# Two attention blocks, a bottleneck and a spectral layer on eight cores: whole tiles in the MLPs, one joined spectrum, a bank of its own for the last transposes

## The chip, the cores and the metric

The kernel runs on the 8 cores of one Trainium2 chip. Each core takes one 16 x 16 image of the batch of eight and does all of its work alone; nothing is exchanged. The metric is the device time of the slowest core in microseconds (us). Each core has five engines with instruction queues of their own: TensorE (PE, matrix products), VectorE (DVE), ScalarE (ACT), GpSimd (POOL) and SyncE (SP, here only DMA issues). They meet through semaphores.

## The reference, cut to what matters

The image is 256 tokens of 192 channels, in float32. Four layers follow one another:

```
x = L0(x)   # layer norm; qkv; attention in windows of 14 x 14 (padded), 12 heads of 16,
            # with relative positions; projection; x += ; layer norm; x += gelu(n @ w1 + b1) @ w2 + b2 (192 -> 768 -> 192)
x = L1(x)   # h = layer norm(x) @ W1 + b1 (192 -> 12); h = h * sigmoid(1.702 h); x += h @ W2 + b2 (12 -> 192)
x = L2(x)   # f = rfft2(x), 144 modes, 8 blocks of 24 channels
            # o1 = relu(f (complex) @ w1 + b1); o2 = o1 (complex) @ w2 + b2
            # x += irfft2(softshrink(o2, 0.01))
x = L3(x)   # as L0
```

## The kernel before, in words

**Layout.** Tokens lie in two tiles of 128 partitions (TILES = 2), the residual `x_res` is [128, 2, 192]. Every product needs the channels on the partitions, so a layer norm (class `Norm`, L209) does statistics on DVE (`moments_dve`), a square root on ACT (`std_act`) or a power on POOL (`rstd_pool`), the scaling on DVE (`normalise_dve`), two transposes on PE for each tile (`transposes_pe`), and then ACT saves one half of the channels and DVE the other, with gain and bias (`save_act`, `save_dve`), into `xnT`. Each product in float32 shows as two matmul instructions in the trace, a transpose as one.

**Order.** The order of work is written out by hand, for each engine one queue (the functions `_` from L1154 on): L0's front, attention and MLP, then `bottleneck()` (L1), `fourier()` (L2), then L3's three parts. PSUM has 8 banks, and every stage names its banks by number. Where PE would stand idle, `keep_warm(n, bank)` (L189) multiplies a tile of zeros n times.

**Front** (`front_pe`, L445). Both tiles are transposed and saved, then the three products (two for queries, one for keys) run over all 256 tokens. ACT loads the table of the exponential after its two saves (L893), then copies the products out. The relative positions (L469) wait for both copies of the queries and for the 8 loads of `rel_pos`, all issued by SP.

**Attention** (`attention_pe`, L643) goes over 16 units in 8 pairs. For each unit: scores (L535), maxima on DVE (L768), exponentials on ACT (L929), transposes of the probabilities (L572), a copy of them to SBUF (`save_pt`, L377, ACT or DVE), outputs (L598, L613, L627). The transposes of even units write bank 4, those of odd units bank 6, so unit u waits until unit u-2 has been copied (L566).

**MLP** (`mlp_pe`, L683). The second layer norm is pipelined by tile: tile 0 is normalised, transposed and saved before tile 1, whose reciprocal root is taken by POOL. The first four steps (`STEPS`, L62) are products of one tile, the other four of both. ACT loads the table of Gelu ahead of its first save of `xnT` (L947).

**Bottleneck** (L975): norm, product to 12 hidden values with channels on partitions ([12, 256], L1003), sigmoid on ACT with a scaled bias, a gate on DVE (L1029), product back (L1008), and DVE adds it to `x_res` (L1034) after it has added the output bias there (L1027).

**Fourier** (L1040): `x_res` times the Fourier matrix (L1081, both halves c of the channels, two tiles each) gives `[96, 288]`, real and imaginary parts side by side; ACT copies it; a complex product (`mix`, three matmuls) and a relu with bias on ACT, once for real and once for imaginary parts (L1113); a second `mix`, again two bias additions on ACT (L1119); DVE clips (L1127) and subtracts (L1130); PE transposes (L1094); DVE copies; the inverse matrix (L1101); DVE adds to `x_res` and takes the moments for L3. Three zero products stand ahead of each group of transposes.

## Time and profile before

| | us |
|---|---|
| median of 3 runs (124.49 to 125.02) | 124.98 |
| profiled execution, device time | 124.08 |
| its span, slowest core (all cores 122.0 to 122.3) | 122.3 |
| PE busy, with the zero products | 113.3 |
| ACT, DVE, POOL busy | 75.6, 66.5, 39.6 |

PE, PEld, DVE, ACT and POOL are the engines, PEld is the weight load of PE; SPq is SP's queue. L12 is line 12 of the kernel before. "Idle before" is the time that an engine stood before an instruction or a run of them, with what ended it. All rows below are of core 7, the slowest.

### The profile page before, as it was taken

How to read it: one execution, taken by the hardware profiler on the slowest of the kernel's cores; microseconds unless marked ns; L12 is line 12 of the kernel's file. 1: busy time of each engine (PE TensorE's matmuls, PEld its weight loads, DVE VectorE, ACT ScalarE, POOL GpSimd, SP SyncE). 2: the span in 40 equal slices, each digit the busy share in tenths (PEclk: the TensorE clock that was granted, in tenths of full speed). 3: DMA queues.
4: the chain of work that ended last, by engine and by line, in shares of the span. 5: the costliest groups of instructions: out<-in, count | busy, mean ns of one | idle time of the engine just before them, and what ended most of it. 6: DMA issues, size and time to landing. Idle time of an engine off the chain costs nothing.

```text
span 122.3 us, 3392 instructions; the slowest of 8 cores (122.0 to 122.3 us)
## 1 busy us (share of the span) xinstructions
PE 113.3 (93%) x1320; PEld 92.7 (76%) x1320; DVE 66.5 (54%) x180; ACT 75.6 (62%) x238; POOL 39.6 (32%) x105
## 2 busy tenths in 40 slices
PE   6999999899999689998999999999999999968991
PEld 6977997575768579894778998898766576857980
DVE  5655377789764730078403482527878885563011
ACT  4187299999775644443546018829999976575330
POOL 8699705034510187038400003550105251010000
PEclk9999999999999999999999999999999999999999
DMA  3627789200068921279000000000000000000001
GB/s 93 114 43 125 169 160 217 79 5 0 10 113 145 255 78 22 41 169 279 10 0 0 5 0 0 0 5 0 3 0 5 0 5 3 5 0 0 0 0 64
DMA packets 6691, 6.80 MB, mean 56 GB/s; under 512 B 722, under 2 KB 5970, under 8 KB 6676
## 3 DMA queue, kind: packets, MB, share of 16 engines
q1 hardware_dynamic: 6532, 6.49, 23.9%
q8 instruction: 10, 0.16, 0.5%
q10 hardware_dynamic: 144, 0.10, 0.3%
q14 instruction: 5, 0.04, 0.1%
HBM read 6.39 MB, written 0.20 MB: 54 GB/s over the span
## 4 chain that ended last, share of the span: by engine, by line
PE 57%; ACT 17%; SPq 6%; DVE 6%; DMA 6%; issue 3%; POOL 2%; ACTq 0%; POOLq 0%
PE ps L705 9%; ACT probs L929 8%; PE ps L572 7%; SPq L197 6%; PE ps L695 6%; DMA vectors_along_channels<-in_along 6%; PE ps L192 5%; PE ps L598 4%; PE ps L535 4%; PE ps L457 2%; PE ps L552 2%; ACT L202 2%; PE ps L636 2%; PE ps L1101 2%; PE ps L1081 2%
## 5 line engine op out<-in xcount | busy, mean ns | idle before, releaser
L929 ACT ACTIVATE probs<-ps,neg_max 112x196 f32<-112x196 f32 (+1 forms) x64 | 26.7, 454 | 0.5 <-DVE neg_max L768 0.5
L192 PE MATMUL ps<-idle_operand 128*128 128x128 f32 x122 | 18.7, 304 | 1.0 <-DVE idle_operand L1260 1.0
L768 DVE TENSOR_REDUCE neg_max<-ps 112x2 f32<-112x392 f32 (+1 forms) x32 | 16.7, 560 | 4.6 <-PE ps L535 3.3
L192 PEld LDWEIGHTS ps<-idle_operand 128*128 128x128 f32 x122 | 17.2, 217 | 1.7 <-DVE idle_operand L1260 1.0
L572 PE MATMUL ps<-constants_and_vectors,probs 112*98 112x112 f32 (+1 forms) x128 | 17.0, 268 | 0.5 <-ACT probsT L377 0.5
L572 PEld LDWEIGHTS ps<-constants_and_vectors,probs 112*98 112x98 f32 (+1 forms) x128 | 12.1, 127 | 5.1 <-issue 3.5
L929 ACT ACTIVATION_READ_ACCUMULATOR probs<-ps,neg_max 112x1 f32 (+1 forms) x64 | 15.1, 236 | 0.0
L705 PE MATMUL ps<-xnT,L_w 96*128 96x128 f32 (+1 forms) x64 | 13.1, 332 | 1.9 <-ACT xnT L266 1.9
L952 ACT ACTIVATE hT<-ps,constants_and_vectors 128x128 f32<-128x128 f32 (+1 forms) x16 | 6.7, 421 | 10.8 <-PE ps L705 10.6
L705 PEld LDWEIGHTS ps<-xnT,L_w 96*128 96x128 f32 x64 | 10.0, 190 | 3.2 <-ACT xnT L266 2.8
L202 ACT ACT_TABLE_LOAD x9 | 11.5, 1283 | 1.3 <-PEq L1341 1.2
L377 DVE COPY probsT<-ps 98x448 f32<-98x448 f32 (+1 forms) x16 | 9.9, 632 | 1.4 <-PE ps L572 1.4
L535 PE MATMUL ps<-k_pair,q_pair 64*112 64x196 f32 x96 | 10.5, 344 | 0.0
L695 PE MATMUL ps<-L_w,hT 128*128 128x192 f32 x48 | 10.1, 330 | 0.0
L884 DVE TENSOR_TENSOR x_res<-x_res,ps 128x192 f32<-128x192 f32 x4 | 1.4, 355 | 15.4 <-PE ps L695 15.4
L377 ACT COPY probsT<-ps 98x448 f32<-98x448 f32 (+1 forms) x16 | 8.8, 559 | 1.4 <-PE ps L572 1.3
L535 PEld LDWEIGHTS ps<-k_pair,q_pair 64*112 64x112 f32 x96 | 7.4, 172 | 2.4 <-issue 1.5
L773 POOL TENSOR_SCALAR probs<-probs,border_inv 128x196 f32<-128x196 f32 x8 | 7.2, 902 | 6.3 <-DVE border_inv L778 6.0
L695 PEld LDWEIGHTS ps<-L_w,hT 128*128 128x128 f32 x48 | 8.1, 190 | 0.8 <-ACT hT L952 0.4
L244 POOL TENSOR_TENSOR L_ln_rstd<-L_ln_std,exponent 128x1 f32<-128x1 f32 x4 | 2.3, 580 | 18.6 <-DVE L_ln_std L239 18.6
L389 POOL COPY k_pair<-constants_and_vectors 32x1176 f32<-32x1176 f32 (+1 forms) x8 | 7.3, 918 | 2.0 <-DVE x_n L249 1.7
L732 DVE SCALAR_TENSOR_TENSOR q_pair<-ps,constants_and_vectors,q_pair 128x256 f32<-128x256 f32 x12 | 5.2, 478 | 4.4 <-PE ps L506 4.4
(114 smaller groups left out, 185.1 us busy)
## 6 DMA issues: line engine op xcount, KB each, us to landing
L_w<-in_L_conv_mlp_w SPq DMA_DIRECT2D x4, 576.0 KB, 7.7
k_pair<-in_key_onehot SPq DMA_DIRECT2D x6, 98.0 KB, 3.5
L_rel_pos<-in_L_rel_pos SPq DMA_DIRECT2D x16, 24.5 KB, 2.4
L_w_qkv<-in_L_qkv SPq DMA_DIRECT2D x2, 192.0 KB
L_w_proj<-in_L_proj SPq DMA_DIRECT2D x2, 192.0 KB, 5.0
vectors_along_channels<-in_along SPq DMA_DIRECT2D x1, 384.0 KB, 6.1
L_w_qkv<-in_L_qkv SPq DMA_DIRECT2D x2, 144.0 KB, 2.6
dft<-in_dft SPq DMA_DIRECT2D x1, 288.0 KB, 8.0
```

The source lines that it names most:

```text
L192: nc.tensor.matmul(ps[:, bank, 0:128], idle[:, :], idle[:, :], start=True, stop=True)
L197: queue.dma_start(dst, src).then_inc(done, 16)
L202: nc.scalar.activation(unused[:, n:n + 1], epsilon[:, 0:1], function)
L377: copy(probsT[:, u, 0:cols], PT[u][:, 0:cols]).then_inc(pt_saved[by_vector(u)], 1)
L389: nc.gpsimd.tensor_copy(k_pair[rows, slots, 1:WINDOWS, :].rearrange("c s w k -> c s (w k)"), k_bias[rows, 0:n].rearrange("c (s o) -> c s o ...
L535: mm = nc.tensor.matmul(S[bank][0:QHALF, t, :], q_pair[rows, par, slot, QHALF * t:QHALF * t + QHALF], k_pair[rows, slot, 0, :], start=True ...
L572: mm = nc.tensor.transpose(PT[u][:, at:at + q], probs[0:q, u % RING, t, HALF * k:HALF * k + HALF], start[0:q, 0:q])
L695: return nc.tensor.matmul(ps[:, Y_BANKS[t], 0:C], hT[:, f, 128 * t:128 * t + 128], w2[:, f, :], start=f == 0, stop=f == FT - 1, skip_group ...
L705: mm = nc.tensor.matmul(ps[:, H_BANKS[step % 3], 0:n], w1[:, k, 128 * f:128 * f + 128], xnT[0:CH, k, 128 * tiles[0]:128 * tiles[0] + n], s ...
L768: nc.vector.tensor_reduce(neg_max[0:rows, u % RING, :], S[s_bank(u)][0:rows, :, :], AXX, ALU.max, negate=True).then_inc(max_done, 1)
L773: op(probs[:, u % RING, t, :], probs[:, u % RING, t, :], border_inv[:, u % RING, t:t + 1], None, ALU.mult).then_inc(border_ready[t], 1)
L929: ex = nc.scalar.activation(probs[0:rows, u % RING, t, :], S[s_bank(u)][0:rows, t, :], ACT.Exp, bias=neg_max[0:rows, u % RING, t:t + 1], a ...
```

## The change

- **L0 and L3, front.** `N1` uses banks (0, 1, 3, 6). PE transposes tile 0, forms the two query products of tile 0, transposes tile 1, forms the key product of tile 0, and then the three of tile 1. In L0 ACT saves both tiles and then loads the table of the exponential, as before, but tile 1's transposes come later. In L3 ACT's order is save tile 0, root of tile 1, table, save tile 1, and tile 0 is normalised within the spectral stage, before tile 1 of the residual is added.
- **L0, loads.** One of the eight loads of relative positions goes from SP's queue to ACT's, after ACT's first table load.
- **Attention, last unit.** Unit 15's transposes write bank 2 and don't wait for unit 13's copy. The last outputs are multiplied into `oT` tile by tile.
- **MLP.** No pipelining by tile: both tiles are normalised (roots on ACT), transposed and saved, then all six steps are products of 256 tokens. ACT loads Gelu's table after its two saves. Seven zero products in place of five after the projection.
- **Bottleneck.** The hidden values are formed with tokens on partitions ([128, 2, 12] in one bank) and the bias is row 97 of the weights. The result is not added to `x_res`. It is transformed itself (a [128, 13] tile whose last column is 1, times the Fourier matrix, saved by DVE), and its product with W2 (whose 13th row is the bias) is accumulated onto the spectrum of `x_res` (`add_to_spectrum`) and onto the image of the inverse transform (`add_to_image`). The two additions of bias and the two additions of the output on DVE are gone.
- **Fourier.** The spectrum of `x_res` is taken as soon as each tile leaves the MLP (`spectrum_of_x`, between the transposes of the bottleneck's norm). The two biases are row 97 of the mixing weights, against rows that POOL sets once to 1 and 0 (`bias_rows_pool`, four memsets near the start). So one relu of [96, 288] on ACT stands for two of [96, 144], the second layer has no step on ACT, and DVE clips and subtracts from PSUM. `add_to_image` stands where three zero products stood, and 3 zero products in place of 9 before L3.

```diff
-            PT = [ps[0:HALF, (4, 6)[u % 2], :] for u in range(UNITS)]
+            PT = [ps[0:HALF, (4, 6)[u % 2] if u < UNITS - 1 else 2, :] for u in range(UNITS)]
...
             def front_pe(pe):
-                for t in range(TILES):
-                    N1.transposes_pe(pe, t)
-                keep_warm(2 if first else 3, REL_BANKS[1])
-                N1.wait_saved(pe)
+                N1.transposes_pe(pe, 0)
+                keep_warm(2, REL_BANKS[1])
+                N1.wait_saved(pe, 0)
...
+                for t in range(TILES):
+                    for n, (bank, at, done) in enumerate(products):
+                        if n == 2:
+                            pe.wait_ge(k_loaded, 16 * len(k_loads))
+                            if t == 0:
+                                N1.transposes_pe(pe, 1)
+                        tokens = slice(128 * t, 128 * t + 128)
...
+                    if t == 0:
+                        N1.wait_saved(pe, 1)
...
-                if u >= 2:
+                if 2 <= u < UNITS - 1:
                     pe.wait_ge(pt_saved[by_vector(u - 2)], saves(u - 2, by_vector(u - 2)))
...
-                keep_warm(5, IDLE_BANKS[0])
-                N2.transposes_pe(pe, 0)
+                keep_warm(7, IDLE_BANKS[0])
+                for t in range(TILES):
+                    N2.transposes_pe(pe, t)
                 keep_warm(2, IDLE_BANKS[1])
-                N2.wait_saved(pe, 0)
+                N2.wait_saved(pe)
...
+                for f in range(FT):
+                    if f >= 3:
+                        pe.wait_ge(h_saved, f - 2)
                     for k in range(2):
+                        mm = nc.tensor.matmul(ps[:, H_BANKS[f % 3], 0:TOK], w1[:, k, 128 * f:128 * f + 128],
+                                              xnT[0:CH, k, :], start=k == 0, stop=k == 1)
...
+                for t in range(TILES):
+                    N2.rstd_dve(dve, t)
+                    N2.normalise_dve(dve, t)
+                N2.save_dve(dve)
...
             def mlp_act(act):
+                N2.save_act(act)
                 load_table(ACT.Gelu, 3 if first else 9)
-                N2.save_act(act, [0])
...
+            def pe_part(pe, spectrum_of_x, dft):
+                spectrum_of_x(pe, 0)
+                spectrum_of_x(pe, 1, [0])
+                N.transposes_pe(pe, 0)
+                spectrum_of_x(pe, 1, [1])
+                N.transposes_pe(pe, 1)
+                keep_warm(2, G_BANK)
                 N.wait_saved(pe)
                 pe.wait_ge(loaded, 16 * len(loads))
+                for t in range(TILES):
+                    for k in range(2):
+                        mm = nc.tensor.matmul(hidden[:, t, :], xnT[0:CH + 1 - k, k, 128 * t:128 * t + 128],
+                                              w1[0:CH + 1 - k, k, :], start=k == 0, stop=k == 1, skip_group_check=True)
                 mm.then_inc(h_product, 1)
-                keep_warm(4, IDLE_BANK)
+                keep_warm(2, G_BANK)
                 pe.wait_ge(gated, 1)
                 for t in range(TILES):
+                    mm = nc.tensor.matmul(ps[0:HID + 1, G_BANK, 0:2 * MODES], hid[:, t, :], dft[:, t, :],
+                                          start=t == 0, stop=t == TILES - 1)
+                mm.then_inc(g_product, 1)
...
+                nc.scalar.activation(gate[:, :, :], hidden, ACT.Sigmoid, scale=SWISH).then_inc(sigmoid_done, 1)
...
+                nc.vector.tensor_tensor(hid[:, :, 0:HID], hidden, gate[:, :, :], ALU.mult).then_inc(gated, 1)
+                dve.wait_ge(g_product, 1)
+                nc.vector.tensor_copy(hid_spec[:, :], ps[0:HID + 1, G_BANK, 0:2 * MODES]).then_inc(g_saved, 1)
...
+            def add_to_spectrum(pe, c, dst):
+                pe.wait_ge(g_saved, 1)
+                return nc.tensor.matmul(dst, w2[:, c * CH:(c + 1) * CH], hid_spec[:, :], start=False, stop=True,
+                                        skip_group_check=True)
...
                 for c in range(2):
-                    for t in range(TILES):
-                        mm = nc.tensor.matmul(ps[0:CH, F_BANKS[c], 0:2 * MODES], x_res[:, t, c * CH:(c + 1) * CH],
-                                              dft[:, t, :], start=t == 0, stop=t == TILES - 1)
-                    mm.then_inc(f_mm, 1)
+                    add_to_spectrum(pe, c, ps[0:CH, F_BANKS[c], 0:2 * MODES]).then_inc(f_mm, 1)
+                pe.wait_ge(rows_set, 4)
...
-                    for t in range(2):
-                        nc.scalar.activation(spec1[:, c, t * MODES:(t + 1) * MODES],
-                                             ps[0:CH, M1_BANKS[c], t * MODES:(t + 1) * MODES], ACT.Relu,
-                                             bias=fb[:, 0, c, t:t + 1]).then_inc(r1, 1)
-                for c in range(2):
-                    act.wait_ge(m2, c + 1)
-                    for t in range(2):
-                        nc.scalar.activation(spec2[:, c, t * MODES:(t + 1) * MODES],
-                                             ps[0:CH, M2_BANKS[c], t * MODES:(t + 1) * MODES], ACT.Identity,
-                                             bias=fb[:, 1, c, t:t + 1]).then_inc(r2, 1)
+                    nc.scalar.activation(spec1[0:CH, c, :], ps[0:CH, M1_BANKS[c], 0:2 * MODES], ACT.Relu).then_inc(r1, 1)
...
-                    dve.wait_ge(r2, 2 * c + 2)
+                    dve.wait_ge(m2, c + 1)
...
                     next_norm.moments_dve(dve, t)
+                    if t == 0:
+                        next_norm.rstd_dve(dve, 0)
+                        next_norm.normalise_dve(dve, 0)
...
-                load(A0, "rel")
+                waits.append((A0["rel"][1], 16 * len(A0["rel"][0])))
+                issue(sp, A0["rel"][0][:7], A0["rel"][1])
...
-                keep_warm(9, 5)
+                keep_warm(3, 5)
```

## Rows read from the trace of the kernel before

**Rows 1.** The page: busy time of PE, granted clock in 40 slices

```profile
PE 113.3 (93%) x1320; PEld 92.7 (76%) x1320; DVE 66.5 (54%) x180; ACT 75.6 (62%) x238; POOL 39.6 (32%) x105
PEclk9999999999999999999999999999999999999999
```

**Rows 2.** The timeline of L0's front: start, duration, engine, work, count, idle before

```profile
5.86 0.60 PE L259 MATMUL ps<-constants_and_vectors,x_n 128*96 128x128 f32 x4
...
6.34 0.80 ACT L266 ACTIVATE xnT<-ps,constants_and_vectors 96x128 f32<-96x128 f32 x2 [1.68 <-PE ps L259]
...
7.16 1.28 ACT L202 ACT_TABLE_LOAD   x1
...
8.57 0.35 ACT L896 COPY qT<-ps 128x256 f32<-128x256 f32 x1
...
9.23 0.37 ACT L896 COPY qT<-ps 128x256 f32<-128x256 f32 x1 [0.31 <-PE ps L457]
...
10.14 1.54 PEld L469 LDWEIGHTS ps<-L_rel_pos,qT 128*32 128x32 f32 x64 [0.48 <-DMA L_rel_pos<-in_L_rel_pos]
```

**Rows 3.** The timeline, values of the borders in L0 and in L3

```profile
18.95 1.20 POOL L398 COPY v_win<-vectors_along_channels 98x192 f32<-98x192 f32 x4 [4.25 <-DMA vectors_along_channels<-in_along]
...
20.24 0.98 ACT L920 COPY v_win<-ps 28x192 f32<-28x192 f32 x3 [0.16 <-POOL v_win L398]
...
86.83 0.97 ACT L920 COPY v_win<-ps 28x192 f32<-28x192 f32 x3
```

**Rows 4.** The timeline, end of L0's attention

```profile
34.80 1.06 ACT L377 COPY probsT<-ps 98x512 f32<-98x512 f32 x2
...
35.53 0.56 PE L572 MATMUL ps<-constants_and_vectors,probs 112*98 112x112 f32 x4 [0.24 <-ACT probsT L377]
```

**Rows 5.** The timeline, start of L0's MLP

```profile
40.41 0.30 ACT L230 ACTIVATE L_ln_std<-L_ln_moments,epsilon 128x1 f32<-128x1 f32 x1 [1.50 <-DVE L_ln_moments L225]
40.72 1.28 ACT L202 ACT_TABLE_LOAD   x1
...
40.94 0.38 DVE L249 TENSOR_SCALAR x_n<-x_res,L_ln_moments,L_ln_rstd 128x192 f32<-128x192 f32 x1
...
41.62 0.18 DVE L225 BATCH_NORM_AGGREGATE L_ln_moments<-L_ln_stats 128x2 f32<-128x6 f32 x1
...
42.62 1.16 PE L705 MATMUL ps<-xnT,L_w 96*128 96x128 f32 x8 [0.38 <-ACT xnT L266]
...
44.59 0.70 PE L705 MATMUL ps<-xnT,L_w 96*128 96x128 f32 x4 [0.59 <-ACT xnT L266]
```

**Rows 6.** The chain of waits in order of time: start, duration, what, count

```profile
50.29 0.86 PE ps L705 x4
51.15 1.17 PE ps L695 x6
...
66.32 0.67 PE ps L192 x6
```

**Rows 7.** The timeline of bottleneck and Fourier

```profile
57.85 0.47 ACT L1017 ACTIVATE L_hid<-ps,L_scaled_b 12x256 f32<-12x256 f32 x1 [1.19 <-PE ps L1003]
...
58.35 0.47 DVE L1029 SCALAR_TENSOR_TENSOR L_hid<-ps,constants_and_vectors,L_hid 12x256 f32<-12x256 f32 x1
...
60.23 2.18 PE L1081 MATMUL ps<-dft,x_res 128*96 128x288 f32 x8
...
61.54 0.40 ACT L1109 COPY spectrum<-ps 96x288 f32<-96x288 f32 x1 [1.71 <-PE ps L1081]
...
66.06 0.31 DVE L1127 TENSOR_SCALAR clipped<-mixed 96x288 f32<-96x288 f32 x1 [5.88 <-ACT mixed L1119]
...
68.38 0.45 DVE L1133 COPY spectrum_T<-ps 96x288 f32<-96x288 f32 x1 [0.18 <-PE ps L1094]
```

**Rows 8.** The timeline, from Fourier to L3's front

```profile
70.17 0.35 DVE L1138 TENSOR_TENSOR x_res<-x_res,ps 128x192 f32<-128x192 f32 x1 [1.33 <-PE ps L1101]
...
77.04 1.54 PEld L469 LDWEIGHTS ps<-L_rel_pos,qT 128*32 128x32 f32 x64 [0.33 <-issue]
```

More of the change, by code:

```diff
@@ L61 @@
 SAVED_BY_VECTOR = (1, 3, 5, 7, 9, 11, 12, 15)
-STEPS = [(0, (0,)), (1, (0,)), (0, (1,)), (1, (1,))] + [(f, (0, 1)) for f in range(2, FT)]
 BORDERS = [u for u in range(UNITS) if UNIT_ORDER[u][0] != "full"]
@@ L891, in front_act @@
             def front_act(act):
-                N1.save_act(act)
-                load_table(ACT.Exp, 1 if first else 7)
+                N1.std_act(act, 0)
+                if first:
+                    N1.std_act(act, 1)
+                act.wait_ge(start_loaded, 16)
+                N1.save_act(act, [0])
+                if first:
+                    N1.save_act(act, [1])
+                    load_table(ACT.Exp, 1)
+                else:
+                    N1.std_act(act, 1)
+                    load_table(ACT.Exp, 7)
+                    N1.save_act(act, [1])
                 for part in range(2):
@@ L946, in mlp_act @@
             def mlp_act(act):
+                N2.save_act(act)
                 load_table(ACT.Gelu, 3 if first else 9)
-                N2.save_act(act, [0])
-                for step, (f, tiles) in enumerate(STEPS):
-                    n = 128 * len(tiles)
-                    act.wait_ge(h_product, step + 1)
-                    nc.scalar.activation(hT[:, f, 128 * tiles[0]:128 * tiles[0] + n], ps[:, H_BANKS[step % 3], 0:n],
-                                         ACT.Gelu, bias=b1[:, f:f + 1]).then_inc(h_saved, 1)
-                    if step == 1:
-                        N2.save_act(act, [1])
+                for f in range(FT):
+                    act.wait_ge(h_product, f + 1)
+                    nc.scalar.activation(hT[:, f, :], ps[:, H_BANKS[f % 3], 0:TOK], ACT.Gelu, bias=b1[:, f:f + 1]
+                                         ).then_inc(h_saved, 1)
             def store_sp(sp):
@@ L1000, in pe_part @@
                 N.wait_saved(pe)
                 pe.wait_ge(loaded, 16 * len(loads))
-                for k in range(2):
-                    mm = nc.tensor.matmul(ps[0:HID, H_BANK, 0:TOK], w1[:, k, :], xnT[0:CH, k, :], start=k == 0, stop=k == 1)
+                for t in range(TILES):
+                    for k in range(2):
+                        mm = nc.tensor.matmul(hidden[:, t, :], xnT[0:CH + 1 - k, k, 128 * t:128 * t + 128],
+                                              w1[0:CH + 1 - k, k, :], start=k == 0, stop=k == 1, skip_group_check=True)
@@ L1011, in act_part @@
+                mm.then_inc(g_product, 1)
+                for t in range(TILES):
+                    mm = nc.tensor.transpose(ps[0:HID + 1, HT_BANK, 128 * t:128 * t + 128], hid[:, t, :], ident)
+                mm.then_inc(hid_turned, 1)
             def act_part(act):
-                nc.scalar.mul(scaled_b1[:, :], b1, SWISH).then_inc(scaled, 1)
                 load_table(ACT.Sigmoid, 5)
                 N.save_act(act)
-                act.wait_ge(scaled, 1)
                 act.wait_ge(h_product, 1)
-                nc.scalar.activation(hid[:, 0, :], ps[0:HID, H_BANK, 0:TOK], ACT.Sigmoid, bias=scaled_b1[:, :], scale=SWISH
-                                     ).then_inc(sigmoid_done, 1)
+                nc.scalar.activation(gate[:, :, :], hidden, ACT.Sigmoid, scale=SWISH).then_inc(sigmoid_done, 1)
@@ L1066, in mix, with bias_rows_pool @@
                                         skip_group_check=True)
+            def bias_rows_pool(pool):
+                for n, tile in enumerate((spec, spec1)):
+                    for part in range(2):
+                        if n or part:
+                            pool.wait_ge(rows_set, 2 * n + part)
+                        nc.gpsimd.memset(tile[CH:CH + 1, :, part * MODES:(part + 1) * MODES], 1.0 - part
+                                         ).then_inc(rows_set, 1)
             def negate_pool(pool):
@@ L1087, in pe_part @@
                 for c in range(2):
-                    pe.wait_ge(r1, 2 * c + 2)
+                    pe.wait_ge(r1, c + 1)
                     mix(ps[0:CH, M2_BANKS[c], 0:2 * MODES], 1, c, spec1[:, c, :]).then_inc(m2, 1)
                 for c in range(2):
-                    keep_warm(3, IDLE_BANK)
+                    if c == 0:
+                        pe.wait_ge(f_ev, 2)
+                        for t in range(TILES):
+                            add_to_image(pe, t, ps[:, Y_BANKS[t], 0:C])
+                    else:
+                        keep_warm(3, IDLE_BANK)
                     pe.wait_ge(shr, c + 1)
@@ L1101, in pe_part @@
                         mm = nc.tensor.matmul(ps[:, Y_BANKS[t], 0:C], idft[:, k, 128 * t:128 * t + 128],
-                                              specT[:, k, :], start=k == 0, stop=k == 2)
+                                              specT[:, k, :], start=False, stop=k == 2, skip_group_check=True)
                     mm.then_inc(y_mm, 1)
```

199 lines of the change are left out of this document (96 added, 103 removed).

## The prediction

> **What bounds the kernel now.** I read the page first. PE is busy 113.3 of 122.3 us, at the full granted clock in every slice, and no other engine passes 62% [rows 1]. A good part of that is products of zeros, so PE's share by itself says little; what counts is where the real work of one stage hands over to the next. For that I read the chain of waits in order of time, then the timeline around each hand-over that the change touches. The reader is to see three kinds of place. In the middles of the two attentions the chain goes between ACT's exponentials and PE, and no instruction there is changed. In the two MLPs, once they run, PE goes back to back [rows 6]. In between stand serial passages in which each engine waits for another: fronts, layer norms, bottleneck, spectral layer. The change acts on those and on the last unit of attention.
>
> **How PE's time is counted.** Two paces are used throughout. Four instructions over 256 tokens take 0.86, so 0.215 each; a tail of six over 192 takes 1.17 until DVE may read, that is 6 x 0.163 plus about 0.2 to 0.25 until PE's result is seen [rows 6]. A pair of transposes is seen by ACT about 0.48 after it starts (5.86 to 6.34), and one save takes about 0.44 with its hand-over (0.80 for two that overlap) [rows 2].
>
> **L0's front: slower.** PE's first transposes start behind the 11 zero products, which stay, so at 5.86 as before. Tile 0 is saved at about 6.8 instead of both tiles at 7.2. Two query products of tile 0 are 8 instructions of 128 columns at 0.112, the pace of the zero products [rows 6]: 0.9, to 7.7. Only then come tile 1's transposes: seen at 8.15, saved at 8.6. ACT's table load stands behind this save. Today it starts at 7.16 and the first copy of queries at 8.57, 1.41 later [rows 2]; now it starts at 8.6 and the copy at 10.0. The second copy follows at 10.4 (PE has both query products by 9.8) and ends at 10.75. The relative positions start then, at 10.8, where today they start at 10.14, held by the last of their loads [rows 2]. That is +0.66. The load moved to ACT's queue lets SP finish these issues some 0.6 earlier, so the loads no longer bind; POOL's four memsets of the bias rows fit mostly into a gap ahead of the layer norm, and what they push (key constants, windows) isn't needed before the values' product two us later.
>
> At this place the Trainium skill, in "ScalarE: Activation LUTs", section "What ACT_TABLE_LOAD costs", puts a switch of tables at about 2.66 us, half of it a drain behind the load. By that, an estimate, the relative positions would start near 12.0 instead of 10.8, and the whole would be 1.25 slower than my sum. The trace doesn't agree: 1.41 from the load's start to the next copy [rows 2], with the small activation between them. I go by the trace.
>
> Part of the 0.66 comes back. From the relative positions to the copy of the border values L0 takes 10.10 (10.14 to 20.24), L3 takes 9.79 (77.04 to 86.83) [rows 2, 3, 8]. The difference of 0.31 is ACT waiting for POOL, which waits for the load of the value bias until 18.95 [rows 3]. With everything before it 0.66 later, ACT comes to this copy at 20.6, and POOL is done at 20.2 even if the load isn't earlier. So L0's front costs 0.66 - 0.31 = 0.35. Bounds: 0, if tile 1 is saved soon enough to put the table under PE's work; +0.9, if the recovered part stays lost and the copies queue up further.
>
> **The last unit, twice.** Unit 15's transposes stand 0.24 idle and start 0.73 after ACT's first copy of probabilities began (34.80 to 35.53) [rows 4]. The last exponentials end where this copy starts on the same engine, so PE could go on when it is done with unit 14. By the idle time that is 35.29 and saves 0.24. But the weight loads ahead waited too, and the last exponentials are seen by about 35.05 to 35.1; between 0.24 and 0.48 I take 0.40. What is late next: the corner outputs need unit 13's copy, which ends at 35.35, before unit 15's transposes are through. The outputs need DVE's copy of unit 15, which moves along. Halving the last multiplication gives nothing, since PE is busy with the first half of the projection meanwhile. Two blocks: -0.8.
>
> **The MLPs, twice.** Today ACT's root of tile 0 (40.41) is followed by Gelu's table (40.72, 1.28 long) and only then by the first save, and PE starts at 42.62; tile 1 stops PE once more until 44.59 [rows 5]. After: DVE does both tiles' statistics first, without tile 0's normalisation (0.38, and 0.2 for the reciprocal as for another small operation) between them, so tile 1's moments are known at 41.80 - 0.57 = 41.23. Root 0.30, reciprocal 0.2, normalisation 0.38 with hand-overs [rows 5]: 42.2. Transposes seen 0.48 later, save 0.44: PE starts at 43.2, which is 0.6 later than now. The table load then runs from 43.15 to 44.6 beside PE's first three products of 256 tokens (12 x 0.215 = 2.6, to 45.8, three banks), and two Gelus (0.47 each, as the sigmoid on 256 columns [rows 7]) are done by 45.5, so nothing waits for it. From the start, first tile's output is seen after 0.25 + 24 x 0.215 + 18 x 0.163 + about 0.15 for the last Gelu (there today too) = 8.5, at 51.7. Today it is seen at 51.15 + 1.17 = 52.32 [rows 6]. That is -0.65 each, -1.3 for two. Bounds for one: 0, should the longer front eat it all; -0.9, if the roots come earlier.
>
> **Bottleneck and spectrum.** The spectrum of x is 8 instructions of 288 columns, 2 x 0.96; it fills the time of today's seven zero products up to the two transposes, and costs nothing: the last quarter fits between the two normalisations. The hidden product is 8 instructions with 12 columns. The trace has no such thing. Nothing is the lower bound; the upper is the zero products' pace, 8 x 0.112 = 0.9 [rows 6]. I take 0.7 and 0.25 until seen: 57.65, against 57.81 now. Sigmoid on 24 columns takes 0.31 instead of 0.47 on 256, and the gate 0.18 instead of 0.47 (small operations take 0.30 on ACT and 0.18 on DVE) [rows 5, 7]: PE goes on at 58.2. Then come steps that weren't there: 4 instructions of 288 (0.96 + 0.25), to 59.45; DVE copies [13, 288] for 0.45 as it copies [96, 288] now [rows 7]; then 2 instructions for the first half (0.48 + 0.25). ACT's copy of the first half starts at 60.75 instead of 61.54 [rows 7]. The larger gain is behind it. Now PE is still busy with the second half until 60.23 + 1.94 = 62.17 when the first is copied, so mixing starts there. After, it starts at 61.2. The mixing is 24 instructions back to back on PE either way and ends at 66.32 [rows 6], now 1.0 earlier. What ACT loses in bias steps (two halves of 0.65 on the way to each clip) is not worth 0.65 more: today three zero products and now `add_to_image` (4 x 0.163 = 0.65) stand on PE ahead of the transposes, and after them three zero products again, and PE comes to the transposes about as late as the data. So the last copy goes from 68.38 to 67.4. In all -0.95; bounds -0.4 (hidden product and hand-overs dear) and -1.5 (PE isn't the bound there).
>
> The clip now reads PSUM. Copying [96, 288] from PSUM takes 0.45, the clip of the same size from SBUF 0.31 [rows 7]; so 0.14 more for each half, hidden, as PE is the later one by 0.4. "VectorE: DVE Perf Modes", section "Why PSUM operands drop a tier", in the Trainium skill says that a PSUM operand in float32 falls to one element a cycle. By that, an estimate, the clip costs 0.45; the copy's row agrees, and the rule speaks against this edit only where DVE is last.
>
> **L3's front.** Tile 0 is normalised before tile 1 is added, so PE starts tile 0's products some 0.8 earlier, but tile 1 is late by the same serial DVE work, and the table stands between ACT's two saves. Worked through from DVE's addition at 70.17 [rows 8]: tile 0 saved +3.3, tile 1's transposes at +4.2, saved +5.1, the query products seen +5.9 and +6.35, the second copy done +6.75, against 6.87 to the relative positions now (70.17 to 77.04) [rows 8]. -0.1, bounds +0.3 and -0.4.
>
> **Sum.** +0.35 - 0.8 - 1.3 - 0.95 - 0.1 = -2.8. The span goes from 122.3 to 119.5, the profiled execution from 124.08 to 121.3. The median of the runs shown is 0.9 above that execution, so I put the forecast at 124.98 - 2.8 = 122.2. The terms' own bounds won't all fall on one side; for this case alone 121.4 to 123.1.
>
> **Rivals.**
> 1. The whole-tile MLP gives nothing (term 0 instead of -1.3). For it: the front of each MLP is 0.6 longer, and PE's three waits today are all short. Against it: eight instructions of one tile with waits in between vanish, and the table goes under PE. Time: 124.98 - 1.5 = 123.5.
> 2. The joined spectrum is no shorter, since its chain has one more transform and one more trip to DVE, and L0's front pays its full +0.9. For it: the new hidden product has no row. Against it: today's spectrum of x (1.94 of PE, in the chain) is gone from the path. Time: 124.98 + 0.9 - 0.8 - 1.3 - 0.1 = 123.7.
> 3. Slower: the granted clock falls. Place: from the bottleneck to L3's front, where zero products go from 7, 4, 1 and 9 to none, 2, none and 3 while tiny products and transposes take over. Price: every us of needed PE work at 1.2 GHz instead of 2.4 GHz costs another us. It decides when 2.8 us of such work are hit; if all of L3's front (some 6 us of busy PE) is, the time is 124.98 - 2.8 + 6 = 128.2. Against it: the clock is full in every slice [rows 1] across stalls of 0.6 us, and no gap in the new chain is over about 1 us.
> 4. The change doesn't do what it says: a wait that I haven't seen ties the early spectrum to later work (the spectral weights' load, say, which is issued long before). Within 0.5% of before. Little speaks for it.
>
> **Chances.** Forecast 0.66; rival 1, 0.12; rival 2, 0.12; rival 3, 0.05; rival 4 or the like, 0.05. The range for 8 in 10: the forecast's own low end and some more, 121.2, up to the two milder rivals, 123.6. What a measurement here can tell from no change is about 0.5%, 0.6 us: faster than 124.4 has 0.90, within 0.05, slower 0.05.
>
> **What would show it.** In the profile of after: relative positions in L0 at 10.8, not 10.14, and ACT's wait for POOL gone; unit 15's transposes right behind unit 14's; in both MLPs a table load beside PE's products, these starting 0.6 later and running without a stop for 8.3 us; the first mixing product 1.0 earlier after the bottleneck's saves, with PE back to back until the inverse transform; L3's front of about 6.8 us. Wrong would be: idle PE in the middle of the MLP waiting for Gelu, a hidden product of over 1 us, a slice under 9 in the clock's row, or a gain in a place that I gave none, such as the middles of the attentions.

## The result, and the profile after

The changed kernel takes 130.51 us (median of 4 runs, 129.93 to 131.37), the kernel before 125.0 in the same job: a ratio of 1.045 (95% interval 1.038 to 1.052). I had said 122.2, between 121.2 and 123.6, so the forecast is wrong, in sign too. The profiled execution took 130.41 us, 6.3 more than that of before. A ratio leaves out executions that took over 1.5% more than the fastest of the same kernel, or in which one die took over 1% more than the other at a lower clock; the medians and ranges in us count them.

The page of the changed kernel: span, busy time of each engine, two rows of the 40 slices (a slice is 3.2 us here), and the chain of waits by engine.

```profile
span 128.6 us, 3375 instructions; the slowest of 8 cores (124.7 to 128.6 us)
...
PE 116.5 (91%) x1310; PEld 93.7 (73%) x1310; DVE 65.6 (51%) x181; ACT 72.9 (57%) x229; POOL 39.9 (31%) x107
...
PEclk9999999999999999995559999999999999999999
DMA  3639793000371000535910000000000000000001
...
PE 55%; DMA 17%; ACT 15%; DVE 5%; POOL 2%; issue 2%; SPq 1%; ACTq 0%
```

Three things are new against [rows 1]. The chain that ended last has 17% of one DMA in it, 21.8 us. The clock's row has three slices at 5, half speed. And the cores, which lay within 0.3 us before, now end between 124.7 and 128.6, as a late transfer would make them. The same page has all 17% on one transfer, the spectral layers' weights. Here is the middle of that chain (start, duration, what, count):

```profile
34.73 21.79 DMA L_weights<-in_L_weights
56.59 1.17 POOL L_weights L1113
57.76 1.16 POOL v_win L397 x4
58.92 0.54 POOL L_ln_rstd L243
...
62.82 1.57 PE ps L1029 x8
...
65.44 2.03 PE ps L1035 x4
```

In this view SP issues the load at 34.73 and it lands at about 56.5. Then POOL negates a block of these weights, fills windows, and only then forms the reciprocal roots that the bottleneck's layer norm needs. The timeline of the same core (as in [rows 7], idle time before and its releaser in brackets) shows who else stands:

```profile
37.25 16.04 SPq L196 DMA_DIRECT2D L_w_qkv<-in_L_qkv  x4
...
43.42 1.28 ACT L201 ACT_TABLE_LOAD   x1
43.45 2.85 PE L710 MATMUL ps<-xnT,L_w 96*128 96x256 f32 x12
...
56.55 2.23 PE L1121 MATMUL ps<-dft,x_res 128*96 128x288 f32 x6 [3.56 <-DMA L_weights<-in_L_weights]
56.59 1.17 POOL L1113 TENSOR_SCALAR L_weights<-L_weights 97x384 f32<-97x384 f32 x1 [11.35 <-DMA L_weights<-in_L_weights]
...
58.88 1.09 POOL L243 TENSOR_TENSOR L_ln_rstd<-L_ln_std,exponent 128x1 f32<-128x1 f32 x2
...
62.62 1.78 PE L1029 MATMUL ps<-L_weights,xnT 97*128 97x12 f32 x8
```

PE waits 3.56 for the load before its first product of x's early spectrum, POOL 11.35 before the negation. (That product reads only x and the transform's matrix; it waits because one semaphore counts all the loads of the spectral layer, the weights among them.) SP's next four issues span 16.04, the first of them alone 14.60. In the kernel before, on the same core:

```profile
33.80 0.59 SPq L197 DMA_DIRECT2D L_weights<-in_L_weights  x1
34.43 3.32 SPq L197 DMA_DIRECT2D L_w_qkv<-in_L_qkv  x4
...
45.84 1.17 POOL L1070 TENSOR_SCALAR L_weights<-L_weights 96x384 f32<-96x384 f32 x1
```

There the four issues take 3.32, and the negation waits for no load. At 43.45 the changed kernel's MLP is still as I forecast (43.2, table load beside the products). So the trouble begins behind it, and the timeline names the load. How the load went can be read from windows of the same core (stretch; length, then busy time and count of PE, PE's weight loads, DVE, ACT, POOL; granted clock; share of the 16 DMA engines; GB/s):

```profile
45.00:51.00 6.00, 6.00 (x33) 5.52 (x32) 0.00 (x0) 2.27 (x6) 0.24 (x1) 1.00 0.07 23
54.00:57.00 3.00, 0.45 (x2) 0.37 (x3) 0.26 (x2) 0.00 (x0) 0.41 (x1) 1.00 0.45 108
57.00:60.00 3.00, 1.87 (x7) 0.73 (x6) 0.38 (x1) 0.00 (x0) 2.97 (x7) 0.60 0.30 80
60.00:63.00 3.00, 3.00 (x13) 2.51 (x13) 1.20 (x4) 0.91 (x2) 2.42 (x3) 0.50 1.00 247
63.00:66.00 3.00, 3.00 (x13) 2.42 (x14) 0.18 (x1) 1.54 (x3) 1.23 (x2) 0.50 0.63 170
```

From 45 to 51 us the DMA engines are busy 0.07, about 1/16, and move 23 GB/s: one engine works and fifteen rest. The stretch from 54 to 57 has PE busy 0.45 of 3. In the next one the granted clock is 0.60, then 0.50, 1.2 GHz instead of 2.4: the hidden product is 1.78 long where I had put 0.7 and 0.25 until seen, and the four instructions of 288 columns are 2.03 long where I had put 0.96 and 0.25.

That gives the theory, which the experiments below test. The bias as row 97 of the weights makes this load, and the bottleneck's, one of 97 partitions, and such a load goes through a single DMA engine. The Trainium skill says the same in "DMA: Bandwidth & Descriptors", section "Why a DMA increments its semaphore by 16 and not by 1": a transfer is shared out over the largest number of engines, 16 at most, that divides the slowest dimension of both its sides. 97 is a prime and so gets one. The trace agrees (0.07 and 23 GB/s). I had not applied this to row 97.

The arithmetic fits in size. The spectral load has 97 x 768 x 4 = 298 KB (291 KB on the page, which counts 1024 bytes), at 23 GB/s 13.0 us; the bottleneck's, issued 1.7 earlier, has 84 KB, 3.6 us. That is 16.6 of the 23.4 us from the first issue to the last landing. The other loads of this stretch take their share of the rest; how much was not measured.

### The profile page after: what moved, and what is told of

Its sections match the earlier page's. It is cut to its first block, busy times and chain, and to the rows that moved or that the text cites. A ratio compares the mean times of both kernels' runs of the same rounds, so it can differ in the third digit from the quotient of the medians.

```text
span 128.6 us, 3375 instructions; the slowest of 8 cores (124.7 to 128.6 us)
## 1 busy us (share of the span) xinstructions
PE 116.5 (91%) x1310; PEld 93.7 (73%) x1310; DVE 65.6 (51%) x181; ACT 72.9 (57%) x229; POOL 39.9 (31%) x107
## 4 chain that ended last, share of the span: by engine, by line
PE 55%; DMA 17%; ACT 15%; DVE 5%; POOL 2%; issue 2%; SPq 1%; ACTq 0%
DMA L_weights<-in_L_weights 17%; ACT probs L952 8%; PE ps L578 7%; PE ps L191 6%; PE ps L710 4%; PE ps L541 4%; PE ps L703 3%; PE ps L604 3%; PE ps L512 3%; PE ps L475 3%; PE ps L485 2%; PE ps L558 2%; PE ps L459 2%; PE ps L258 2%; ACT L201 2%
## 5 line engine op out<-in xcount | busy, mean ns | idle before, releaser
L578 PE MATMUL ps<-constants_and_vectors,probs 112*98 112x112 f32 (+1 forms) x128 | 16.6, 268 | 0.0
L191 PE MATMUL ps<-idle_operand 128*128 128x128 f32 x90 | 15.6, 328 | 1.0 <-DVE idle_operand L1306 1.0
L191 PEld LDWEIGHTS ps<-idle_operand 128*128 128x128 f32 x90 | 14.4, 240 | 1.1 <-DVE idle_operand L1306 1.0
L265 ACT ACTIVATE xnT<-ps,constants_and_vectors 96x128 f32<-96x128 f32 x10 | 4.5, 454 | 14.6 <-PE ps L258 14.5
L710 PE MATMUL ps<-xnT,L_w 96*128 96x256 f32 x48 | 11.9, 383 | 0.2
L974 ACT ACTIVATE hT<-ps,constants_and_vectors 128x256 f32<-128x256 f32 x12 | 5.6, 470 | 7.5 <-PE ps L710 7.5
L710 PEld LDWEIGHTS ps<-xnT,L_w 96*128 96x128 f32 x48 | 8.8, 189 | 1.4 <-ACT xnT L265 0.6
L703 PE MATMUL ps<-L_w,hT 128*128 128x192 f32 x48 | 9.5, 330 | 0.0
L229 ACT ACTIVATE L_ln_std<-L_ln_moments,epsilon 128x1 f32<-128x1 f32 x8 | 2.3, 294 | 12.0 <-DVE L_ln_moments L224 12.0
L406 POOL COPY x_win<-xnT 96x56 f32<-96x56 f32 (+2 forms) x8 | 1.9, 281 | 18.4 <-ACT xnT L265 18.4
```

The lines of the kernel that those rows point to most:

```text
L191: nc.tensor.matmul(ps[:, bank, 0:128], idle[:, :], idle[:, :], start=True, stop=True)
L265: nc.scalar.activation(xnT[0:CH, 0, 128 * t:128 * t + 128], self.turned(t, 0), ACT.Identity, scale=vector(self.gain, 0), bias=vector(self. ...
L578: mm = nc.tensor.transpose(PT[u][:, at:at + q], probs[0:q, u % RING, t, HALF * k:HALF * k + HALF], start[0:q, 0:q])
L703: return nc.tensor.matmul(ps[:, Y_BANKS[t], 0:C], hT[:, f, 128 * t:128 * t + 128], w2[:, f, :], start=f == 0, stop=f == FT - 1)
L710: mm = nc.tensor.matmul(ps[:, H_BANKS[f % 3], 0:TOK], w1[:, k, 128 * f:128 * f + 128], xnT[0:CH, k, :], start=k == 0, stop=k == 1)
L974: nc.scalar.activation(hT[:, f, :], ps[:, H_BANKS[f % 3], 0:TOK], ACT.Gelu, bias=b1[:, f:f + 1]).then_inc(h_saved, 1)
```

## The experiments

Ratios are to the kernel before in the same job, with the 95% interval.

**Taking row 97 out of the loads.** The tiles keep 97 partitions; each load is two, of 96 partitions and of one. The first kernel splits both loads, the second the spectral one alone.

```diff
-            loads = [(weights[:, :], a["L1_weights"])]
+            loads = [(weights[0:CH, :], a["L1_weights"][0:CH]), (weights[CH:CH + 1, :], a["L1_weights"][CH:CH + 1])]
...
-                     (fw[:, :, :, 0:2, :].rearrange("p n c t o -> p (n c) (t o)"), a["L2_weights"])]
+                     (fw[0:CH, :, :, 0:2, :].rearrange("p n c t o -> p (n c) (t o)"), a["L2_weights"][0:CH]),
+                     (fw[CH:CH + 1, :, :, 0:2, :].rearrange("p n c t o -> p (n c) (t o)"), a["L2_weights"][CH:CH + 1])]
```

> After, with the two loads of 97 partitions (spectral and bottleneck weights) each split into one of 96 and one of 1 partition, nothing else. Theory A (the load of 97 partitions goes through one DMA engine, lands at 56.5 instead of about 44, and PE, POOL's reciprocal roots and then the granted clock suffer from it): landing at or before 46, first spectrum product right behind the MLP, the clock full, time 121.5 to 122.8 against 125.0 before. Rival B (the bottleneck has too little PE work without the zero products and loses the clock whatever the load does): landing early, but the clock still at 1.2 GHz around 57 to 66, time 126 to 129.

> After, with only the load of the spectral weights split (96 + 1 partitions); the bottleneck's small load keeps 97 partitions. Theory A, if one engine works off rows at a steady pace: the small load (82 KB against 291 KB) takes about 0.28 of the large one's 21.8 us, some 6 us, as now, and is needed only at 57, so the time is that of both split within 0.3. If its 97 rows instead hold up SP's queue, the later loads are issued up to 6 us late and the time is 0.5 to 3 us above the one with both split.

Both split: 122.4 us (122.11 to 122.7), ratio 0.9785 (0.9756 to 0.9815). Spectral alone: 122.37, 0.9785 (0.9749 to 0.9821). So the one more partition in the load of the spectral weights costs 8.1 us (130.51 - 122.4), and the rest of the change makes the kernel 2.6 us faster, where I had forecast 2.8. The bottleneck's load with its 97 partitions harms nothing when it is the only one of this kind; it is small and has 20 us until it is needed. The timeline of core 1, the slowest with both split:

```profile
8.74 1.28 ACT L201 ACT_TABLE_LOAD   x1
...
36.52 2.33 SPq L196 DMA_DIRECT2D L_w_qkv<-in_L_qkv  x4
...
44.99 1.17 POOL L1114 TENSOR_SCALAR L_weights<-L_weights 97x384 f32<-97x384 f32 x1
...
52.61 1.62 PE L1122 MATMUL ps<-dft,x_res 128*96 128x288 f32 x6
...
53.08 0.57 POOL L243 TENSOR_TENSOR L_ln_rstd<-L_ln_std,exponent 128x1 f32<-128x1 f32 x1 [5.76 <-DVE L_ln_std L238]
...
56.21 1.06 PE L1029 MATMUL ps<-L_weights,xnT 97*128 97x12 f32 x8
```

SP's four issues take 2.33 instead of 16.04, the negation is at 44.99, the roots wait for DVE and no longer behind a load, and the early spectrum starts at 52.61 with no wait for a DMA. The page of this kernel has the clock at 9 in every slice. The kernel with both loads split was timed a second time, beside the runs on single parts further down:

> After with both loads split, again, beside the three variants of it below: 0.9785 of before, 122.3.

It gave 122.34, 0.9788 (0.9745 to 0.9832).

**Row 97 alone, in the kernel before.** Its spectral weights get a row of zeros that no product reads.

```diff
-            fw = sb("L2_weights", [CH, 2, 2, 3, CH])
+            fw = sb("L2_weights", [CH + 1, 2, 2, 3, CH])
...
-    shared["L2_weights"] = blocks.reshape(CH, 4, 2 * CH)
+    shared["L2_weights"] = np.concatenate([blocks.reshape(CH, 4, 2 * CH), np.zeros((1, 4, 2 * CH), np.float32)])
```

> The kernel before, with one row of zeros added to the spectral weights and their tile, so that their load has 97 partitions; products use the first 96. Theory A: landing 20 to 22 us after its issue at 33.8, so at about 56, POOL's negation at 56 to 57, the bottleneck's reciprocal roots behind it near 58.5 instead of 53.6: 3.5 to 5 us slower, plus what the clock loses, 128.5 to 131.5. Rival B: no change, 125.0.

It took 127.32 us (126.91 to 131.98), 1.0167 (1.012 to 1.0214). One row of zeros more in a load costs 2.1 us by the ratio, with everything else as it was. The sign is as expected, the size is below the 128.5 to 131.5 of the forecast. The kept trace is of the execution of 131.98; this is its slowest core, core 1:

```profile
54.27 1.18 POOL L1070 TENSOR_SCALAR L_weights<-L_weights 97x384 f32<-97x384 f32 x1 [8.50 <-DMA L_weights<-in_L_weights]
```

The negation starts at 54.27 on this core and between 51.0 and 54.3 over the eight, where the changed kernel has 55.4 to 58.4. Counted from the issue of the load it is 18.4 us on average over the cores, against 22.0 in the changed kernel, so 3.6 less. That is as much as the 84 KB of the bottleneck's load take at 23 GB/s; here that load has 96 partitions. That the two loads of 97 share one engine is an inference from this number. Without the row of zeros the negation is at 45.84 on the slowest core of before.

The kernel before needs the weights later, as it has no early spectrum, and so most of its cores lose little. In the three executions that the ratio counts, the median of all core spans is 122.6, against 122.2 without the row; the slowest cores end at 125.1 to 125.8, each with a granted clock of 0.986. In the trace the five cores whose negation starts by 51.97 end at 121.9 to 122.3, as without the row; those at 53.05, 53.66 and 54.27 end at 123.4, 125.4 and 130.2. POOL's reciprocal roots, which stand behind the negation, are wanted at 53.6 in the kernel before (core 7).

**How many partitions.** Padding the spectral weights with zeros to 104 and to 112 partitions, with the bottleneck's load left at 97, tells whether "more than 96" is dear, or "a number that shares out badly".

```diff
-            fw = sb("L2_weights", [CH + 1, 2, 2, 3, CH])
+            fw_all = sb("L2_weights", [104, 2, 2, 3, CH])
+            fw = fw_all[0:CH + 1]
```

> The same with 104 partitions, 312 KB; 104 = 8 x 13. If a load is spread over the largest number up to 16 that divides its partitions, 13 engines take it and it lands before 47: 122.4. If only a multiple of 16 is spread and everything else goes to one engine: landing near 57, 130 to 131.5. If a power of two is wanted, 8 engines: about as fast as the 13.

> After, with the spectral weights padded by 15 rows of zeros to 112 partitions and loaded by one DMA, 336 KB instead of 291. If the count of 97 partitions is what keeps the load on one engine, since it doesn't divide over the 16, and 112 = 7 x 16 does: landing before 46 in spite of 15% more bytes, time 122.4 as with the split. If it is the second write into a tile of 97 partitions or the bytes: landing at 55 or later, 130.

104 rows: 122.6 us, 0.9833 (0.9782 to 0.9884). 112 rows: 122.43, 0.9832 (0.9767 to 0.9897). The negation in the timeline of core 6 with 104 rows:

```profile
47.14 1.17 POOL L1114 TENSOR_SCALAR L_weights<-L_weights 97x384 f32<-97x384 f32 x1 [1.87 <-DMA L_weights<-in_L_weights]
```

The same line of core 2 with 112 rows:

```profile
45.95 1.17 POOL L1114 TENSOR_SCALAR L_weights<-L_weights 97x384 f32<-97x384 f32 x1 [0.69 <-DMA L_weights<-in_L_weights]
```

More rows and more bytes (320 and 344 KB), and the negation starts some 10 us sooner than with 97 (55.4 to 58.4). Neither the bytes nor passing 96 is the trouble, the number is. By that rule of the Trainium skill 104 gets 13 engines and 112 gets 16. Over the cores the negation starts at 45.2 to 47.1 and at 44.5 to 46.8; that many engines are at work is shown, 13 against 16 (or 8) isn't resolved.

**Where the 8.1 us go.** Two kernels leave the load as it is. In the first POOL's reciprocal roots go ahead of the negation and the windows; the second adds to it 18 zero products on PE ahead of the early spectrum, so that PE does not rest while it waits.

```diff
+                B["pool"](pool)
                 F["negate_pool"](pool)
                 A3["fill_values_pool"](pool)
-                B["pool"](pool)
...
+                keep_warm(18, 6)
                 spectrum_of_x(pe, 0)
```

> After, with POOL's two reciprocal roots of the bottleneck's norm ahead of the negation of spectral weights and the fill of border values; the slow load stays. Theory A with PE as the later one: PE still waits until 56.5 for the load at the first spectrum product, but tile 0 is normalised by then, so its transposes come at about 57.5 to 58.5 instead of 59.9: 1 to 3 us faster than after, 127.5 to 129.5. If the roots behind the negation cost nothing of their own: no change, 130.5.

> After with POOL's reciprocal roots first (as in the run before) and 18 products of zeros in front of the first spectrum product, 3.9 us of work in a wait that lasts 3.6 us; the slow load stays. Theory A: the granted clock stays at 2.4 GHz through the wait, and what is left over the version with split loads (122.4) is the wait itself: 126 to 127.5. The difference to 129.7 without these products, 2 to 3.5 us, is the clock's. If the clock falls all the same or its fall costs nothing: 129.5 to 130.

Roots first: 129.73 us (129.11 to 130.81), 1.0414 (1.0347 to 1.0482), a little less gained than expected. Zero products too: 127.51 (126.65 to 127.58), 1.0201 (1.0148 to 1.0254), at the upper end of what was expected. Windows of the slowest core with the roots first, with the columns of the windows above:

```profile
54.00:57.00 3.00, 0.00 (x0) 0.00 (x0) 1.22 (x5) 0.00 (x0) 0.82 (x2) 0.89 0.63 168
57.00:60.00 3.00, 2.09 (x5) 1.30 (x6) 0.00 (x0) 0.00 (x0) 2.05 (x5) 0.50 0.24 47
```

The same windows of the slowest core that has the zero products too:

```profile
54.00:57.00 3.00, 3.00 (x28) 2.85 (x26) 0.96 (x4) 0.00 (x0) 0.62 (x1) 1.00 0.71 154
57.00:60.00 3.00, 2.36 (x12) 1.61 (x12) 0.36 (x1) 0.36 (x1) 2.27 (x5) 1.00 0.28 58
```

PE at rest, and the clock is 0.89 and then 0.50; PE on zero products, and it is 1.00 in both stretches and on all eight cores. With the roots first and no zero products the cores differ: on cores 0 and 6 PE waits 2.5 us for the load and the clock stays at 1.00, on this slowest core it waits 4.58.

So of the 8.1 us the clock is 129.73 - 127.51 = 2.2, and what is left with the clock kept is 127.51 - 122.4 = 5.1: the wait for the load and whatever SP's late issues add. The roots' place behind the negation is 130.51 - 129.73 = 0.8, which is not clear of noise, as the two intervals overlap. This holds for the slowest core, which sets the time. The median of all core spans goes from 127.3 to 125.1, 124.0 and 120.2: there the roots' place is worth 2.2, the clock 1.1 and the rest 3.8.

**The parts of the change, with the loads split.** Each of these kernels is the one with both loads split, with one part as before. The bank of the last unit's transposes:

```diff
-            PT = [ps[0:HALF, (4, 6)[u % 2] if u < UNITS - 1 else 2, :] for u in range(UNITS)]
+            PT = [ps[0:HALF, (4, 6)[u % 2], :] for u in range(UNITS)]
...
-                if 2 <= u < UNITS - 1:
+                if u >= 2:
```

> After with both loads split, and unit 15's transposes in bank 6 behind the copy of unit 13 as before. If the bank is worth what I forecast, 0.4 for each block: 0.8 slower than both split. The profile of both split says 0.35 for L3, so 0.7.

The MLP pipelined by tile, as before, with its five zero products in place of seven (on PE, DVE, ACT and POOL; here the list of steps and a part of ACT's work):

```diff
+STEPS = [(0, (0,)), (1, (0,)), (0, (1,)), (1, (1,))] + [(f, (0, 1)) for f in range(2, FT)]
...
-                N2.save_act(act)
                 load_table(ACT.Gelu, 3 if first else 9)
...
+                N2.save_act(act, [0])
```

> After with both loads split, and the two MLPs pipelined by tile as before. The profile of both split shows each MLP 0.55 shorter than before, my sum had 0.65: 1.0 to 1.3 slower than both split. Rival 1 of the prediction (the whole tiles give nothing): no change.

The joined spectrum, from the other side: the kernel before with all edits to attention, MLP and fronts, and the spectral layer and its weights untouched.

> The kernel before with all of the change's edits to the two attention blocks, their MLPs and fronts, and the zero products ahead of L3, but with bottleneck and spectral layer as before (their weights in 96 partitions, biases on ACT and DVE, result added to the residual). Both split is at 0.9788 of before. If the joined spectrum is worth the 0.7 us that the profile of both split shows from the MLP's first addition to the spectral layer's: 0.984 to 0.986 of before, 123.0 to 123.3. By my sum (0.95): 123.3. If it gives nothing (rival 2): 122.4.

Bank as before: 123.64 us, 0.9884 (0.983 to 0.9938); against 0.9788 the bank is worth 1.0% or some 1.2 us, more than expected. MLP as before: 123.34, 0.9883 (0.9832 to 0.9934), so the whole-tile MLP is worth 1.0 to 1.2. Spectral layer as before: 122.85 (122.54 to 123.13), 0.9824 (0.9779 to 0.987), a little under the expected 0.984 to 0.986, so the joined spectrum with its biases is worth about 0.5. All six executions with the MLP as before (123.19 to 124.42) lie above all six of the split kernel (122.18 to 123.09), and four of six with the bank as before do (122.91 to 124.48), so both parts are worth something; how much is known to some 0.6 us. The third effect is not clear of the noise in the time.

The core spans are steadier. Their median is 120.15 with both loads split, 120.95 with the bank as before, 121.1 with the MLP as before and 120.7 with the spectral layer as before: 0.8, 0.95 and about 0.5. The rest of the 1.2 for the bank is a matter of single cores. In three of the six executions with the bank as before, and in two of six with the MLP as before, one or two cores have a granted clock of 0.986 and end 0.8 to 1.5 us after the next core.

**A better version.** ACT's load of the Exp table stands between its two saves in L0's front, as the change has it in L3's, on top of the split loads.

```diff
                 if first:
-                    N1.save_act(act, [1])
                     load_table(ACT.Exp, 1)
+                    N1.save_act(act, [1])
```

> After with both loads split, and in L0's front ACT loads the table of the exponential between its two saves, as in L3, so beside PE's first query products instead of behind the second save. Theory: the relative positions start at 10.2 to 10.4 instead of 11.0, and ACT's copy of the border values no longer finds POOL late (its fill ended at 18.8 here): 0.5 to 0.7 faster than both split. Rival: the front isn't on the path or the recovered time is lost at the border values: no change.

121.93 us (121.81 to 124.21), 0.9745 (0.9702 to 0.9789): 0.4 less than the split kernel beside it, a little under what was expected, and the fastest of all kernels here. The two intervals overlap, but six of its seven executions (121.81 to 121.98) lie under all six of the split kernel (122.18 to 123.09). The kept trace is of the seventh; this is its timeline on core 3, at full clock:

```profile
6.47 1.28 ACT L201 ACT_TABLE_LOAD   x1
...
10.33 1.75 PE L475 MATMUL ps<-L_rel_pos,qT 128*32 128x112 f32 x64 [0.28 <-DMA L_rel_pos<-in_L_rel_pos]
```

The table loads 2.3 earlier than in the split kernel (8.74 on its core 1), under PE's query products, and the relative positions start at 10.33, 0.7 earlier than there (11.02 on its core 7), with the last of their own loads as the new limit.

## Why the prediction was wrong

The step that failed is "the spectral layers' biases as rows of the weights". I priced the arithmetic it saves and costs, and gave the load of the weights, with its 97 partitions, no price at all. The runs put +8.1 us there, three times the whole sum of -2.8: through one DMA engine the load lands at 56.5, where the early spectrum would start at 52.6. Rival 4 named the place, "the spectral weights' load, say, which is issued long before", but with an end at no change and a chance of 0.05. Issued long before was true and not enough: it is issued at 34.7, and it takes 21.8.

Rival 3 had the clock at 0.05, for want of zero products from the bottleneck on. The clock did fall, in that place, and cost 2.2. But what set it off here was PE resting behind the load, not the missing zero products: with both loads split the same few zero products stand there, and in twelve executions no core's mean clock is under 0.998. Nor is the clock safe there. In the trace with the MLP as before, loads split, core 0 is granted 0.65 from 62 to 64 us and 0.50 from 64 to 66, with no such rest ahead of it: PE is busy 1.69 and 1.85 of the two stretches of 2 us before. On core 2 it is busy as much, 1.69 and 1.85, and keeps 1.00. Why one core falls and the other does not stays open. "Little speaks for it" and "no gap in the new chain is over about 1 us" both leaned on the unpriced load.

The other steps can be read off the kernel with both loads split. Its chain of waits on core 7, the core of the rows of before:

```profile
11.02 1.74 PE ps L475 x64
...
39.50 0.36 DVE x_res L883
...
51.90 0.37 DVE x_res L897
...
60.92 0.70 PE ps L1097 x2
...
69.03 0.36 DVE x_res L1180
...
75.85 1.74 PE ps L475 x64
...
104.34 0.37 DVE x_res L883
...
117.71 0.35 DVE x_res L897
```

The same places in the kernel before are at 10.14 [rows 2] and 70.17 [rows 8], and in its chain at

```profile
39.41 0.36 DVE x_res L863
...
52.35 0.37 DVE x_res L884
...
62.41 0.49 PE ps L1062 x2
...
77.11 1.67 PE ps L469 x64
...
105.94 0.36 DVE x_res L863
...
119.86 0.35 DVE x_res L884
```

The difference at each place, less the difference at the one before, gives each stage:

| stage | predicted | measured |
|---|---|---|
| L0: front +0.35, last unit -0.40 | -0.05 | +0.09 |
| L0's MLP | -0.65 | -0.54 |
| bottleneck and Fourier | -0.95 | -0.69 |
| L3's front | -0.10 | -0.12 |
| L3, last unit | -0.40 | -0.34 |
| L3's MLP | -0.65 | -0.55 |
| sum | -2.8 | -2.15 |

- **L0's front.** The relative positions start 0.88 later, not 0.66: 11.02 against the 10.8 predicted. As predicted it is ACT's table load behind the second save that does it; with the load between the saves they start at 10.33. ACT's wait for POOL at the border values is gone, as predicted.
- **Last unit.** By the profile 0.34 in L3; with the bank as before the median core span is 0.8 longer for both blocks, as predicted, and the time of the slowest core 1.2.
- **MLP.** Rival 1, that it gives nothing, falls: -0.54 and -0.55 in the profile, 0.95 in the median core span, 1.0 to 1.2 in the time. The predicted terms as written add up to 0.62 and were put at 0.65. The predicted start at 43.2 was 43.45 in the changed kernel.
- **Joined spectrum.** Rival 2 falls too, though the gain was over-sized. The hidden product, of which no row of before told, is 1.06 until seen, where I took 0.95. So the prediction's own sign of being wrong, a hidden product of over 1 us, came up by a little even without the slow load. The first mixing product comes at 60.92 instead of 62.41; less the 0.45 that the kernel is ahead by then, that is 1.04 earlier, as predicted. Behind it 0.35 is lost again: `add_to_image` takes 0.84 on PE where zero products took 0.67, and the rest lies in hand-overs that I haven't split further. The timed run gives 0.5, within its noise, the median core span the same.
- **Sum.** -2.15 in the profile, -2.6 by the medians (125.0 to 122.4). Without the load the forecast of 122.2 would have stood 0.2 from the time, but part of that is luck: the stages give only three quarters of the 2.8, and the profiled execution, forecast at 121.3, took 122.11. The median core span falls by 2.0 to 2.2 (122.2 to 120.2 in one job, 122.4 to 120.15 in another). The rest comes from the slowest core, which ends some 1.0 us after the median in the runs of before and 0.4 after it with the loads split; nothing in the sum was about that.

What stays open: why SP's next issue stands for 14.6 us behind a load on one engine, and how much of the 5.1 is that (L3's weights are issued later too). With the zero products in, the Fourier stage's addition on core 7 is 3.1 later than with split loads (72.17 against 69.03) and this core's span 3.2 longer, so on this core hardly anything is lost after it. The slowest core's is 4.5 longer. The cores rank by their load there: negation at 55.23 and 55.52 with spans of 123.1 and 123.3, at 57.73, the latest, with 124.8, the longest. That a wait of the early spectrum for the transform's matrix alone would hide some of it wasn't tried.

## What to carry to other kernels

A row appended to a tile (a bias, a row of ones) changes the shape of its load, and so the load's price: look at the partition count of every transfer that an edit touches, not only at its instructions. The kernel before already has such a row, the bias in `w_qkv`, a tile of 97 partitions, and loads it by itself (`q_loads`, L304): 96 rows and one. If the count shares out badly, load the appended row by itself or pad it; here either gave back some 8 us. An odd entry in a chain of waits, here 17% of one DMA with the DMA row near zero, points to a transfer on one engine, and a clock at half behind it can be its consequence: here it was, and zero products in the wait showed it.

## What I had not expected of the hardware

One more partition, 96 to 97, took a load of the spectral weights from landing before 45 us to 56.5, with one of 16 DMA engines at 23 GB/s; 104 and 112 partitions landed by 47.1. With a second such load of 84 KB ahead of it, it took 3.6 us longer from issue to use (22.0 against 18.4), as if both stood in line for one engine. SP's queue stood for 16.04 us in four issues that take 1.9 to 3.3 otherwise. And PE's rest of 3.56 us was followed by 1.2 GHz in the profile up to 66 us; keeping it busy with zero products in the wait bought 2.2 us back, though they did no useful work.
